# A three-layer decoder on one core: logits transposed, and four reorderings around the ends of the attentions

**Profiler page.** One profiled execution on the slowest core, in us unless ns is written; L12 is line 12 of the kernel. 1 busy time (PEld: TensorE's weight loads), 2 busy tenths in 40 slices (PEclk: granted clock), 3 DMA queues, 4 the chain that ended last, 5 costly groups with the idle time before them and its releaser, 6 DMA issues.

```text
span 833.4 us, 16945 instructions
## 1 busy us (share of the span) xinstructions
PE 811.3 (97%) x6171; PEld 708.1 (85%) x6171; DVE 430.4 (52%) x917; ACT 482.8 (58%) x1548; POOL 233.3 (28%) x227
## 2 busy tenths in 40 slices
PE   8999999999999998999989999999999999999998
PEld 7778888888888887877877899999999999999997
DVE  4564575466457568978976545542234222432223
ACT  5556555545545558888987466544644464444543
POOL 3444334223332456778876100000000000000000
PEclk9999999999999999999999999999999999999999
DMA  6311000000000047675750333000000000000000
GB/s 206 101 52 40 1 2 2 2 1 1 2 26 2 1 96 159 123 157 124 151 134 24 95 99 89 26 27 1 1 1 8 18 0 0 0 26 1 1 1 26
DMA packets 21641, 38.02 MB, mean 46 GB/s; under 512 B 4152, under 2 KB 4672, under 8 KB 21568
## 3 DMA queue, kind: packets, MB, share of 16 engines
q1 hardware_dynamic: 20688, 36.45, 17.4%
q10 hardware_dynamic: 880, 0.60, 0.3%
HBM read 24.45 MB, written 6.29 MB: 37 GB/s over the span
## 4 chain that ended last, share of the span: by engine, by line
PE 85%; DVE 5%; ACT 4%; DMA 2%; POOL 2%; issue 2%; SPq 1%; ACTq 0%; POOLq 0%
PE Y L739 28%; PE A L739 27%; PE S L739 11%; PE T L866 6%; PE S L857 3%; PE O L900 3%; ACT probs L1163 3%; PE S L838 2%; PE O L887 2%; PE S L845 1%; DVE probs L1342 1%; DMA wst<-in_pieces 1%; DVE nm L1333 1%; POOL probs L1592 1%; DMA arena<-stage 1%
## 5 line engine op out<-in xcount | busy, mean ns | idle before, releaser
L1163 ACT ACTIVATE probs<-S,nm 128x128 f32<-128x128 f32 x512 | 180.9, 384 | 119.1 <-DVE nm L1333 119.1
L739 PEld LDWEIGHTS Y<-arena,PT 128*128 128x128 f32 x1536 | 200.0, 191 | 11.0 <-DVE PT L1239 1.3
L1239 DVE TENSOR_TENSOR PT<-probs,PT 128x512 fp32r<-128x512 f32 x128 | 89.0, 696 | 229.5 <-ACT PT L1219 229.5
L739 PE MATMUL Y<-arena,PT 128*128 128x256 f32 x1536 | 203.8, 283 | 0.3
L1592 POOL TENSOR_TENSOR probs<-probs,rinv 128x512 f32<-128x512 f32 x128 | 133.8, 1046 | 210.7 <-DVE rinv L1338 210.7
L739 PE MATMUL A<-XT,arena 128*128 128x512 f32 x612 | 159.8, 395 | 0.0
L1219 ACT ACTIVATE PT<-probs 128x512 fp32r<-128x512 f32 x128 | 80.8, 631 | 105.7 <-PE Y L739 105.3
L739 PEld LDWEIGHTS A<-XT,arena 128*128 128x128 f32 x612 | 108.7, 190 | 17.9
L1342 DVE COPY probs<-T 128x512 f32<-128x512 f32 x96 | 66.0, 688 | 108.5 <-PE T L866 108.1
L1163 ACT ACTIVATION_READ_ACCUMULATOR probs<-S,nm 128x1 f32 x512 | 114.0, 223 | 0.0
L739 PE MATMUL S<-XT,arena 128*128 128x512 f32 x384 | 99.9, 395 | 0.0
(11 more groups left out here) (128 smaller groups left out, 987.8 us busy)
## 6 DMA issues: line engine op xcount, KB each, us to landing
wst<-in_pieces SPq DMA_DIRECT2D x43, 256.0 KB, 2.7
arena<-arena SPq DMA_DIRECT2D x96, 64.0 KB, 2.0
arena<-stage SPq DMA_DIRECT2D x48, 128.0 KB, 4.1
stage<-arena SPq DMA_DIRECT2D x16, 256.0 KB, 2.4
craw<-in_ctxT SPq DMA_DIRECT2D x4, 512.0 KB, 4.7
out<-craw SPq DMA_DIRECT2D x8, 256.0 KB, 2.0
xs<-in_x SPq DMA_DIRECT2D x3, 512.0 KB, 5.2
craw<-in_pieces SPq DMA_DIRECT2D x6, 256.0 KB, 5.2
```

The costliest lines, as they stand in the source:

```text
L739: mm = pe.matmul(acc, lhs[a], rhs[b], start=first and i == 0, stop=last and i == 2, skip_group_check=shared)
L1163: last = act.activation(probs[:, ring(ph, g, n), u * P:(u + 1) * P], S[n % 2][:, u * P:(u + 1) * P], ACT.Exp, bias=nm[:, n % 4, u:u + 1], ...
L1239: dve.tensor_tensor(out_, src, hi.bitcast(F32), ALU.subtract).then_inc(sem_, 1)
```

**Starting point.**

| what | us |
|---|---|
| median of 3 runs | 835.48 (835.37 to 837.06) |
| the profiled execution's own time | 835.17 |
| its span | 833.4 |
| TensorE matmul busy | 811.3 (97%) |
| TensorE weight load busy | 708.1 (85%) |
| VectorE busy | 430.4 (52%) |
| ScalarE busy | 482.8 (58%) |
| GpSimd busy | 233.3 (28%) |
| two of the four normalising operations of ScalarE for the feed-forward's first group, at 429.40 us of the span | 0.97 |

**Computes.**

```python
x = x + attn(layernorm(x))             # Q, K, V from x; per 128 tokens
x = x + xattn(layernorm(x), ctx, ctx, mask)
# feed-forward, on xf = layernorm(x)
logits = xf @ gate_w.T + gate_b
logits = logits * rsqrt(mean(logits * logits) + eps) * rms_w
gates = softmax(logits / 0.5)
g = max(gates); norm_g = g / (g + 1e-6)
h = gelu(einsum('nd,edh->neh', xf, w1) + b1)
y = einsum('neh,ehd->ned', h, w2) + b2
x = x + (y * norm_g).sum(axis=1)
```

**Modification.**

- The gate's logits are computed transposed: the gate is the stationary operand and 512 tokens move, ScalarE copies the 16 x 512 result to SBUF, and TensorE transposes it back tile by tile. `LT` lies in the tile that held the self-attention's V.
- In the last group of the second attention, the second output chunk is split in two halves by VectorE straight from PSUM, in place of a VectorE sum and two GpSimd operations.
- The second half's keys are staged before the low half of its queries is stacked.
- Statistics and norm of the feed-forward's first group come several slots sooner.
- In the second attention's slots beside the self-attention's last output projection, the V projections come ahead of that projection.
- The sixth up-projection of group 0 runs ahead too, and two loads of expert weights move by one slot.

```diff
+        LT = qkv[0:2 * EXPERTS, 0:GT]
...
+        STATS2 = {-13: ALL[:2], -12: ALL[2:]}
+        AGGR2 = -11
+        NORM2 = {-7: ALL[:2], -5: ALL[2:]}
...
+            if ph == 2 and opening(g) and name in ("stats", "norm", "aggr"):
+                tiles = {"stats": STATS2, "norm": NORM2, "aggr": {AGGR2: None}}[name]
+                return [] if v not in tiles else [()] if name == "aggr" else [(tiles[v],)]
...
-        FIRST_EXPERTS = ((1, 5), (1, 7), (1, 9), (2, 5), (2, 12), (2, 13))
-        FIRST_LOWS = ((1, 6), (1, 9), (1, 10), (2, 9), (2, 13), (2, 14))
+        FIRST_EXPERTS = ((1, 5), (1, 7), (1, 10), (2, 5), (2, 12), (2, 13))
+        FIRST_LOWS = ((1, 6), (1, 9), (1, 11), (2, 9), (2, 13), (2, 14))
...
-        UP_AHEAD = {5: (0,), 8: (1,), 11: (2,), 12: (3,), 14: (4,)}
+        UP_AHEAD = {5: (0,), 8: (1,), 11: (2,), 12: (3,), 14: (4,), 16: (5,)}
...
-            (("scores", "cross", (0, 0)), ("proj", "proj", (3, 6)), ("pv", "cross", (0, 5)),
-             ("transpose", "cross", (0, 3)), ("v", "v", (0, 0)), ("qk", "qk", (0, 0))),
+            (("scores", "cross", (0, 0)), ("v", "v", (0, 0)), ("proj", "proj", (3, 6)),
+             ("pv", "cross", (0, 5)), ("transpose", "cross", (0, 3)), ("qk", "qk", (0, 0))),
...
-                    stack_queries(g, 1, PAIRS)
+                    stack_queries(g, 1, PAIRS, ((0, 0), (1, 0)))
                     stage_keys(g, 1)
+                    stack_queries(g, 1, PAIRS, ((2, 1),))
                     stack_keys(g, 1)
...
             def logits(g):
                 pe.wait_ge(xt_lo, xte(2, g, KD - 1))
+                for i, (k, s) in enumerate(((0, 0), (0, 1), (1, 0), (1, 1))):
+                    mm = pe.matmul(T[0:2 * EXPERTS, :], gate[:, k, :, :].rearrange("p s e -> p (s e)"),
+                                   XT[:, s, k, :], start=i == 0, stop=i == 3)
+                mm.then_inc(lt_ps, 1)
+
+            def logits_back(g):
+                pe.wait_ge(lt_copy, g + 1)
+                pe.sem_inc(pe_gate, 1)
                 for t in range(TILES):
-                    for i, (k, s) in enumerate(((0, 0), (0, 1), (1, 0), (1, 1))):
-
-                        mm = pe.matmul(T[:, t * 2 * EXPERTS:(t + 1) * 2 * EXPERTS],
-                                       XT[:, s, k, t * P:(t + 1) * P],
-                                       gate[:, k, :, :].rearrange("p s e -> p (s e)"),
-                                       start=i == 0, stop=i == 3)
+                    mm = pe.transpose(T[:, t * 2 * EXPERTS:(t + 1) * 2 * EXPERTS], LT[:, t * P:(t + 1) * P],
+                                      ident[0:2 * EXPERTS, 0:2 * EXPERTS])
                 mm.then_inc(lg_ps, 1)
...
+                    if n == 18:
+                        logits_back(0)
...
-                for m in range(5 if first else 0, MCH + lag):
+                for m in range(6 if first else 0, MCH + lag):
...
+                    if m == 4 and not first:
+                        logits_back(g)
+                    if m == 6 and first:
                         down(g, 0)
+                        down(g, 1)
...
+            def logits_copy(g):
+                act.wait_ge(lt_ps, g + 1)
+                act.activation(LT, T[0:2 * EXPERTS, :], ACT.Copy).then_inc(lt_copy, 1)
+
             def weights(ph, g, n):
+                if ph == 2 and n == 17:
+                    logits_copy(0)
...
+                    if m == 2 and not (isinstance(g, int) and g == 0):
+                        logits_copy(g)
...
+                elif g == GROUPS - 1 and n == QUADS - 1:
+                    dve.wait_ge(pv_ps, nth(SLOT_F2, ph, g, n))
+                    dve.wait_ge(oproj, nth(OPROJ, ph, g, -1))
+                    dve.tensor_scalar(AT[:, 1, 0, :], O[:, :], bias[:, BV2 + 1:BV2 + 2], None,
+                                      ALU.add).then_inc(o_hi, 1)
+                    dve.wait_ge(o_hi, nth(SPLIT, ph, g, 1))
+                    dve.scalar_tensor_tensor(AT[:, 1, 1, :], O[:, :], bias[:, BV2 + 1:BV2 + 2],
+                                             AT[:, 1, 0, :].bitcast(F32), ALU.add, ALU.subtract
+                                             ).then_inc(o_lo, 1)
...
             def out_hi(ph, g, n):
-                if n % 8 == 7:
+                if n % 8 == 7 and (g, n) != (GROUPS - 1, QUADS - 1):
...
             def out_low(ph, g, n):
-                if n % 8 == 7:
+                if n % 8 == 7 and (g, n) != (GROUPS - 1, QUADS - 1):
```

More of the change, by code:

```diff
@@ L257, in build @@
         f2_ps = sem("f2_ps")
+        lt_ps = sem("lt_ps")
+        lt_copy = sem("lt_copy")
         lg_ps = sem("lg_ps")
@@ L673, in queries, with stack_queries @@
                                  ).then_inc(kq_first if r == 0 and us == FIRST_PAIRS else kq_in[r], 16)
-            def stack_queries(g, r, us):
+            def stack_queries(g, r, us, rows=((0, 0), (1, 0), (2, 1))):
                 stack_free(g, r)
-                for i, s in enumerate((0, 0, 1)):
+                for i, s in rows:
                     queries(g, r, us, i, s)
@@ L1049, in experts @@
                         logits(g)
-                    if m == 5 and first:
+                    if m == 4 and not first:
+                        logits_back(g)
+                    if m == 6 and first:
                         down(g, 0)
+                        down(g, 1)
                     if m >= lag:
```

**Effect.** About level: a run takes 0.47% less time than it did.

The changed kernel took 831.66 us (831.07 to 832.77, 6 runs) against 835.55 us (834.89 to 837.06, 6 runs) of the kernel before on the same chip: a ratio of 0.9953, with a 95% interval of 0.9941 to 0.9966, or 3.9 us less. The profiled execution took 831.07 us, its span was 829.3 us (before: 833.4).

A forecast was written before the change was run, and what follows sets the result against it. The prediction took TensorE to bound the kernel, busy 811.3 of 833.4 us. Its terms, 0.8 + 1.3 + 0.8 + 1.5 + 1.4 = 5.8 us saved, gave 829.7 us, range 826.5 to 832.6.

The forecast's parts named there:

- the order of the transfers: Second half's keys staged ahead of the last queries: starts the read-back TensorE waits 1.8 us for sooner, saving 1.3 us.
- moving the feed-forward's first norm: Around 430 to 440 us: about 2 us of ScalarE's work moves to slots where ScalarE has room, saving 0.8 us.
- the faster split and the sixth up-projection: Last cross-attention output, both halves on VectorE: TensorE starts some 2 us sooner, filler covers the rest; net 1.5 us saved.
- The new wait of about 2 us: Behind the output projection, lacking its filler: residual, expert split and Gelu make TensorE wait about 2 us.
- the transposed logits: Gate logits in four groups: four 512-column matmuls and four small transposes replace 16 matmuls, saving 0.35 x 4 = 1.4 us.
- V's projections ahead of the self-attention's output projection: Fills TensorE's 1.0 us wait for that projection's low half; ScalarE may take part back, leaving 0.8 us saved.

**Why the prediction was right in its direction and its range, and wrong in two terms.**

The measured time, 831.66 us, is faster than 835.55 us by 3.9 us where 5.8 were forecast (829.7 us). The range held, but in part because errors cancelled: one term was too small, and three gave less than forecast or cost time.

**The main cause is the order of the transfers, and it is larger than forecast (1.3 us).** Staging the second half's keys ahead of the last queries, made alone in the kernel before, gave a ratio of 0.9979 (0.9970 to 0.9989), 1.8 us; put back alone in the changed kernel it cost 2.2 us. In the traces it closes two gaps of TensorE, of 1.86 us in the second group and 1.13 us in the last, 3.0 us together; that the runs show less is not settled. The forecast sized this term by the first gap alone. A gap here can cost more than itself: in one profile the granted clock behind the reopened first gap was 0.66 and four transposes took 1.06 us in place of 0.60.

**Step that failed: the gap between 430 and 440 us was ScalarE's, and moving the feed-forward's first norm would save 0.8 us.** The gap was the second wait for the staged keys. The profile put it down to ScalarE, whose operation had merely ended last before it; it stood ahead of the ninth scores step of the last group, the first to read the second half's keys, and went away when only the transfers were reordered. The last of the read-back landed at 433.53 us and the step started at 433.66. The norm's move saved nothing there and cost time where it went: with it undone, the kernel took 829.57 us (ratio 0.9928, 0.9913 to 0.9942), 2.1 us less than the whole change. Keeping only statistics and aggregation early, with the normalising itself and an expert load in their old slots, gave 832.33 us, so the cost is that of VectorE's early work. It was busy 18.66 of 20 us between 400 and 420 us before the change, and the pair of statistics, the aggregation and the step behind it (0.74, 0.37 and 0.25 us at 402 to 405 us, and one more pair of statistics 2.5 us earlier) delay the copies for which the transposes wait. TensorE's waits for those copies rose from 1.1 to 3.6 us with the whole change; 1.4 us of this go with the norm put back (2.2 us), and 1.1 us with the old order of V's projections (2.5 us). The prediction counted ScalarE's work and left VectorE's out. The trace accounts for 1.1 of the 2.1 us. Another 0.3 us is the start of the first cross scores, which differs between profiles without a known cause, and the clock may hold more (five of six runs had a mean clock of 0.999 or more, three of six with the whole change); that rest is not settled.

**Step that failed: at the end of the cross-attention, the faster split and the sixth up-projection would save a net 1.5 us.** The new wait of about 2 us was there as forecast (2.06 us between the output projection and the seventh up-projection, of which four small transposes take 0.4). But it is as long as the gap that it replaces: 1.73 us of idle time behind the projection, against 2.03 us ahead of it with the old split. With split and filler put back the kernel took 831.14 us (0.9931 to 0.9962), no slower. At full clock this part saves 0.25 us: 15.84 against 15.59 us from the last step that multiplies probabilities by V to the ninth up-projection. Idle time was moved from ahead of the output projection to behind it.

**That stretch gained 1.78 us, mostly by the clock, and no single part owns the clock.** The kernel before and the one with reordered transfers alone need 17.37 us for the stretch, at a granted clock of 0.79 and 0.66 in the window from 460 to 465 us. With the old split kept and the rest changed it is 15.84 us at full clock. These 1.53 us are made of three terms. At the lower clock the output projection took 2.60 us against 1.70, and the up-projection behind it 2.01 against 1.58: 1.33 us. Ahead of the projection, 4.25 us became 3.70, as GpSimd's two operations on the last output took 0.88 and 1.60 us before and 0.62 and 1.30 us then: 0.55 us. The logits' transposes back cost 0.35 us, and their faster matmuls save nothing in this group while the old split stands, as TensorE waits for GpSimd anyway. The remaining 0.25 us are the new split's.

The kernel before and the one with reordered transfers alone had a mean clock of 0.999 or more, taken over the whole run, in 1 of 46 and 0 of 12 runs. With the old logits and the new split the share was 6 of 8, with the new logits and the old split 4 of 6. With both new it was 3 of 6 in the changed kernel and, in its variants, 5 of 6 with the norm put back, 2 of 6 with V's old order, 1 of 6 with only the statistics early and 3 of 12 with the old order of the transfers. So either change makes a full clock possible, and neither secures it. Before, 1.9 us of narrow logits matmuls stood directly ahead of a wait of 1.7 us, and each change breaks up or shortens that. But two variants with both new parts still showed a clock of 0.66 and 0.84 behind the output projection, and one of them needed 16.91 us for the stretch where the same code at full clock needed 15.59. This reading is made from few profiles and is argued rather than isolated. The Trainium skill, TensorE: Matmul & The Clock Gate, section What's actually happening, has the gate set by how busy TensorE was recently, with the slow level as the default; by that rule, the traces agree in so far as every fall seen here stands behind an idle gap, and equal gaps did not always bring one.

**Confirmed in size for three of the four groups: the transposed logits.** Forecast were 0.35 us for each of four groups, 1.4 us. In the last three groups together the traces show 0.99 us, 0.33 each; 16 matmuls of 1.68 us became four of 1.02 us or less and four transposes of 0.35 us. With the logits put back the kernel took 832.80 us (0.9951 to 0.9976), 0.9 us more by the ratios. The profiles, both at full clock, show more: 0.95 us in the last three groups and 1.04 us in the first, where the transposes back fall into a wait and the forecast had counted them. The Trainium skill, TensorE: Matmul & The Clock Gate, section LDWEIGHTS, says that loading the stationary operand takes time by its columns: the trace agrees in direction, the 16 columns of the gate taking 94 ns where 128 columns of tokens took 192 ns.

**V's projections ahead of the self-attention's output projection: forecast 0.8 us, 0.44 us in the traces.** The gap of 1.0 us closed, and a little over half was taken back behind it, as the forecast allowed for. It named ScalarE, nearly full there, and ScalarE was busy for all 10 us from 323 to 333 us with either order. But TensorE's waits for ScalarE fell from 0.9 to 0.2 us between 313 and 343 us, and those for VectorE's copies rose from 0.4 to 1.5 us; which of the two engines set the pace is not settled. With the old order the kernel took 832.64 us (0.9944 to 0.9975), a loss of 0.6 us that the intervals do not separate from none.

In the profile before, the first cross scores started at 312.35 us, in all eight other profiles at 313.02 us or later, behind a stacking transfer. So that profile stands up to 1 us better against the others than their later stretches do. No part of the change explains it, as the variant that differs from the kernel before only in later transfers started at 313.35 us; with one profile of the kernel before, the cause stays open.

**What to carry to other kernels.**

A wait that the profile puts down to an engine whose work had gone on without a break may be a DMA: look at what the waiting instruction is the first to read, and whether an earlier group showed the same wait under its right name. Where one engine sets the pace, moving work to earlier slots has to be priced on every engine that the work touches, in the slots that it goes to. When one group of transfers makes a round trip through DRAM, issue the write first and let the independent transfers fill its latency.

**What the runs showed of the hardware.**

- A gap of 1.7 to 1.8 us was followed by a lower clock in some profiles and not in others. Behind the same wait of 1.73 us for the expert weights, the window from 465 to 470 us has 1.00 in the changed kernel and 0.66 in the variant with only the statistics early. Of the changed kernel's six runs, those at a mean clock of 1.0 took 831.07 to 831.42 us and the others, at 0.997 and 0.998, 831.90 to 832.77 us.
- GpSimd's rounding and subtraction of the last output took 0.88 and 1.60 us in the kernel before, beside two subtractions of VectorE that read SBUF only and took 1.70 us together; in the variant with the old split and the new logits, where VectorE began later than GpSimd, 0.62 and 1.30 us. At 443.65 and 445.59 us of the kernel before, the same two operations took 0.61 and 1.30 us, and VectorE's second subtraction took 1.10 us where it mostly takes 0.69. The Trainium skill, SBUF — State Buffer, section Who interferes with whom, has VectorE operations with two SBUF inputs contend with GpSimd's reads; by that rule, the trace agrees in direction, the two GpSimd operations being 0.56 us longer when VectorE had begun first.
